# Starting a mixture-of-experts stage on 16 tiles that are already known, in one block with the attention ahead of it

### What does this kernel compute?

```python
x = L0_attn_x
x = x + _L0_attn_ref(_layernorm(x, axis=-1), ...)
x = x + _L0_ffn_ref(_layernorm(x, axis=-1), ...)     # 8 experts, one for each token
x = x + _L1_attn_ref(_layernorm(x, axis=-1), ...)
x = x + _L1_ffn_ref(_layernorm(x, axis=-1), ...)     # 8 experts, two for each token

def _L1_attn_ref(x, context, Wq, Wk, Wv, Wout, bout):
    ...
    sim = jnp.einsum('hid,hjd->hij', qh, kh) * SCALE
    mean = jnp.mean(sim, axis=-1, keepdims=True)
    sim = (sim - mean) * ATTN_MATRIX_SCALE + mean
    attn = jax.nn.softmax(sim, axis=-1)
    out = jnp.einsum('hij,hjd->hid', attn, vh)
    ...
    return jnp.einsum('bni,iq->bnq', out, Wout) + bout

def _L1_ffn_ref(x, router_w, w1_w, w1_b, w2_w, w2_b, wg_w, wg_b):
    B, S, D, F, E, K = (4, 256, 128, 512, 8, 2)
    probs = jax.nn.softmax(jnp.einsum('bsd,ed->bse', x, router_w), axis=-1)
    token_probs, probs_idx = jax.lax.top_k(probs, K)
    gates = jnp.sum(token_probs[..., None] * jax.nn.one_hot(probs_idx, E, dtype=x.dtype), axis=-2)
    ...
        y = jax.nn.gelu(jnp.einsum('bsd,fd->bsf', x, wgw) + wgb, approximate=False)
        h = y * (jnp.einsum('bsd,fd->bsf', x, w1w) + w1b)
        out = jnp.einsum('bsf,df->bsd', h, w2w) + w2b
        return (acc + out * g[..., None], None)
```

### What does the change do?

The last attention pair is taken out of the loop. In it, VectorE makes a first list from the rows of the first 6 pairs: 16 tiles that are full, whatever the last two pairs bring. The second expert stage is no block of its own any more: each engine goes from its last attention unit into the stage, which begins with these 16 tiles, their rows and weights loaded while the last pair still runs. The routing of the last pair, its scatters and the list of the other 23 tiles are spread over the first 12 tiles of the stage, as pieces called with the tile's number; the lists are read into registers in parts. The list of experts, in both stages, is packed eight to a word of 24 bits, and each engine takes an expert out of its word by a shift and a mask for each tile. In the second stage the weighting of a tile's result by its gate goes from VectorE to ScalarE. The diff is cut to this, most of it without the lines that are only moved or indented.

```diff
-PICKS = 13
+EARLY = 16
+PACK = 8
+STARTS = ((0, 4), (4, 10), (10, 16), (16, 19), (19, 25), (25, 32), (32, 39))
...
+                for k in range(PACK):
+                    pool.memset(place8[:, k:k + 1], float(E ** k))
...
+            def second(ctx, last):
+                return experts(nc, ctx, expert_sems, chain, bank, 1, X, C, (a["w1b"], u2, c1, c2, a["wgb"], cg), expert_i, slots[1], byrow[1],
+                               s_ffn1, 64, out, s_out, start_i, last)
...
+def pack(dve, chain, place8, ef, words, table, lo, n):
+
+    fields = ef[:, 0:n].rearrange("p (w k) -> p w k", k=PACK)
+    chain.run(dve, dve.tensor_tensor(fields, fields, mid_col(place8[:, :], n // PACK), ALU.mult))
+    chain.run(dve, dve.tensor_reduce(words[:, 0:n // PACK], fields, AX.X, ALU.add))
+    chain.run(dve, dve.tensor_copy(table[:, lo // PACK:(lo + n) // PACK], words[:, 0:n // PACK]))
...
+class Last:
+
+
+    def __init__(self, s_table, s_sc, early_landed, rows_landed):
+        self.s_table, self.s_sc, self.early_landed, self.rows_landed = s_table, s_sc, early_landed, rows_landed
+        self.tensor = self.scalar = self.vector = self.gpsimd = None
...
-        def picks(eng, table, name, most, batch, ahead):
-
-            found = []
-
-            def pick(i):
-                while i >= len(found):
-                    lo = len(found)
-                    regs = [eng.alloc_register(f"{name}{layer}_{lo + j}") for j in range(min(batch, NT - lo))]
-                    eng.load(regs, table[0:1, lo:lo + len(regs)])
-                    found.extend(nc.snap(r).with_bounds(min_val=0, max_val=most) for r in regs)
-                return found[i]
-
-            pick(ahead)
-            return pick
...
+    def load(eng, table, name, lo, hi, first):
+
+        if last is not None:
+            eng.wait_ge(last.s_table, 2 if first < EARLY else 3)
+        regs = [eng.alloc_register(f"{name}{layer}_{j}") for j in range(lo, hi)]
+        eng.load(regs, table[0:1, lo:hi])
+        return regs
+
+    def picks(eng):
+
+        words = []
+
+        def pick(i):
+            w = i // PACK
+            if w >= len(words):
+                hi = EARLY // PACK if last is not None and i < EARLY else (NT - 1) // PACK + 1
+                words.extend(nc.snap(r).with_bounds(min_val=0, max_val=E ** PACK - 1)
+                             for r in load(eng, expert_i, "expert", len(words), hi, i))
+            return nc.snap((words[w] >> 3 * (i % PACK)) & (E - 1)).with_bounds(min_val=0, max_val=E - 1)
+
+        pick(0)
+        return pick
+
+    def first_rows(eng):
+
+        found = []
+
+        def pick(i):
+            if i >= len(found):
+                lo, hi = next(s for s in STARTS if s[0] == i)
+                found.extend(nc.snap(r).with_bounds(min_val=0, max_val=slots.shape[0] - P)
+                             for r in load(eng, start_i, "start", lo, hi, i))
+            return found[i]
+
+        pick(0)
+        return pick
+
+    def table(eng):
+
+        return picks(eng)
...
+    def sync(sp):
+        start = first_rows(sp) if start_i is not None else None
+        e = picks(sp)
+        for i in range(NT):
+            if i >= XS_N:
+
+                sp.wait_ge(s_sc[i % 4], 16 * (rounds(4, i % 4) + (i - XS_N) // 4 + 1))
+                sp.wait_ge(s_yg, T0 + i - XS_N + 1)
+            if last is not None and i in (0, EARLY):
+
+                sp.wait_ge(last.s_sc, last.rows_landed if i else last.early_landed)
+            src = slots[i * P:(i + 1) * P, :] if start_i is None else slots[bass.ds(start(i), P), :]
+            sp.dma_start(xs[i % XS_N][:, :], src).then_inc(s_xs[i % XS_N], 16)
+            own = e(i)
+            if gated:
+                if i >= W_N:
+                    sp.wait_ge(s_ha, T0 + i - W_N + 1)
+                sp.dma_start(WG[i % W_N][:, :], wg[:, bass.ds(own * F, F)]).then_inc(s_ew[i % W_N], 16)
+            if i >= W_N:
+                sp.wait_ge(s_hb, T0 + i - W_N + 1)
+            sp.dma_start(W1[i % W_N][:, :], w1[:, bass.ds(own * F, F)]).then_inc(s_ew[i % W_N], 16)
...
+        def result(i):
+            own = e(i)
+            pe.wait_ge(s_rb, T0 + i + 1)
+            pe.wait_ge(s_ra, T0 + i + 1)
+            if i >= 2:
+                pe.wait_ge(s_yb, T0 + i - 1)
+            for t in range(FT):
+                last = pe.matmul(BY[i % 2][:, 0:D], hT[i % 2][:, t * P:(t + 1) * P], w2[:, bass.ds(own * F + t * D, D)],
+                                 start=(t == 0), stop=(t == FT - 1))
+            last.then_inc(s_y, 1)
...
+        pe.wait_ge(s_w, w_count)
+        turn(0)
+        first_half(0)
+        if last is not None:
+            last.tensor(pe, -1)
+        turn(1)
+        second_half(0)
+        for i in range(NT):
+            first_half(i + 1)
+            turn(i + 2)
+            second_half(i + 1)
+            if last is not None:
+                last.tensor(pe, i)
+            result(i)
...
+        def weighed(i):
+
+            act.wait_ge(s_yb, T0 + i + 1)
+            landed(act, i)
+            act.activation(y[i % 4][:, :], y[i % 4][:, :], ACT.Copy, scale=xs[i % XS_N][:, GATE:GATE + 1]).then_inc(s_yg, 1)
+
+        act.wait_ge(s_w, w_count)
+        turned(0)
+        turned(1)
+        bent(0)
+        for i in range(NT):
+            turned(i + 2)
+            bent(i + 1)
+            if last is not None:
+                last.scalar(act, i)
+            if gated and i:
+                weighed(i - 1)
+        if gated:
+            weighed(NT - 1)
...
+        def result(i):
+            if i >= 4:
+                dve.wait_ge(s_sc[i % 4], 16 * (rounds(4, i % 4) + i // 4))
+            dve.wait_ge(s_y, T0 + i + 1)
+            dve.tensor_tensor(y[i % 4][:, :], BY[i % 2][:, 0:D], b2[:, bass.ds(e(i) * D, D)], ALU.add).then_inc(s_yb, 1)
+            if not gated:
...
+        dve.wait_ge(s_w, w_count)
+        rest(0)
+        for i in range(NT):
+            if last is not None:
+                last.vector(dve, i)
+            rest(i + 1)
+            result(i)
...
+            take(i + 2)
+            if last is not None:
+                last.gpsimd(pool, i)
...
-            with eng.Fori(1, PAIRS_N) as tt:
+            with eng.Fori(1, PAIRS_N - 1) as tt:
                 body(tt, tt - 1)
+            body(PAIRS_N - 1, PAIRS_N - 2)
...
+        def early_use(dve):
+
+            chain.run(dve, dve.tensor_scalar(end[:, :], end[:, :], float(EARLY), None, ALU.min))
+            dve.tensor_copy(used[:, 0:1], end[:, 0:1])
+            chain.run(dve, dve.tensor_tensor(used[:, 1:E], end[:, 1:E], end[:, 0:E - 1], ALU.subtract))
+
+        def rest_use(dve):
+
+            chain.run(dve, dve.tensor_tensor(ntl[:, :], ntl[:, :], used[:, :], ALU.subtract))
+            chain.run(dve, dve.tensor_tensor(room[:, 0:E - 1], used[:, 1:E], used[:, 0:E - 1], ALU.subtract))
+
+        def rest_skip(dve):
+            chain.run(dve, dve.scalar_tensor_tensor(skip[:, 0:E - 1], room[:, 0:E - 1], float(P), skip[:, 0:E - 1], ALU.mult, ALU.add))
+            chain.run(dve, dve.tensor_scalar(room[:, E - 1:E], used[:, 0:1], float(P), None, ALU.mult))
+
+        def early_table(dve, u):
+
+            if u == 6:
+                counts(dve, P - 1)
+            if u == 7:
+                before(dve, EARLY)
+                owners(dve, 0, EARLY)
+            if u == 8:
+                skipped(dve, EARLY)
+                starts(dve, EARLY)
+                dve.tensor_copy(start_i[:, 0:EARLY], ef[:, 0:EARLY]).then_inc(s_cum, 1)
+            if u == 10:
+                early_use(dve)
+
+        def ended(tt, u):
+
+            return isinstance(tt, int) and tt == PAIRS_N - 1 and u >= UN
+
+        def at_end(tt, u, unit):
+
+            return isinstance(tt, int) and tt == PAIRS_N - 1 and u == unit
+
+        last = Last(s_cum, s_sc, 64 * (PAIRS_N - 2), 64 * PAIRS_N)
+        stage = second(ctx, last)
+
+        def late_table(dve, step):
+
+            if step == 0:
+                counts(dve, 0)
+            if step == 1:
+                rest_use(dve)
+                before(dve, LATE)
+            if step == 2:
+                owners(dve, EARLY, LATE)
+                skipped(dve, LATE)
+                rest_skip(dve)
+            if step == 3:
+                starts(dve, LATE)
+                dve.tensor_scalar(start_i[:, EARLY:NT], ef[:, 0:NT - EARLY], room[:, E - 1:E], None, ALU.add).then_inc(s_cum, 1)
...
                 load_ffn(sp, a, ffn_loads, s_ffn1)
+                stage.sync(sp)
...
+                def tail(pool, i):
+                    r = PAIRS_N - 1
+                    if i == 4:
+                        copies(r, last_rows)
+                    if 8 <= i < 12:
+                        if i == 8:
+                            planned(r)
+                        scatter(r, last_rows, (i - 8) // 2, (i - 8) % 2)
+
+                last.gpsimd = tail
+                stage.gpsimd(pool)
...
+                        if at_end(tt, u, 13):
```

(260 more changed lines are left out.)

244 lines of the change are left out of this document (58 added, 186 removed).

### Where does the old version spend its time?

The page is one execution under the profiler, slowest core; times in us unless marked ns, Lnnn a source line. Parts: engine busy times, 40 slices in busy tenths (PEclk is TensorE's granted clock), DMA queues, the critical chain, the costliest instruction groups (busy, mean ns, idle before and its releaser), DMA issues. The chain is left out here.

```text
span 721.8 us, 15976 instructions
## 1 busy us (share of the span) xinstructions
PE 613.2 (85%) x4984; PEld 510.8 (71%) x4984; DVE 434.3 (60%) x1563; ACT 318.4 (44%) x849; POOL 179.1 (25%) x249
## 2 busy tenths in 40 slices
PE   3957799899399568999999999999999229999990
PEld 2546798855299536777777777777777129999990
DVE  6589644564056358766666666666666605555553
ACT  1653353136233225655555555555555014545440
POOL 0056681005346400000102020202020313343431
PEclk9979899979789869999999999999999559999995
DMA  7179209550266270000000000000000047585835
GB/s 231 31 140 199 46 5 171 93 147 30 77 181 194 82 185 1 1 1 6 11 0 15 0 15 0 15 0 15 0 15 0 23 133 246 176 283 179 285 113 174
DMA packets 67305, 63.45 MB, mean 88 GB/s; under 512 B 18285, under 2 KB 49010, under 8 KB 66993
## 3 DMA queue, kind: packets, MB, share of 16 engines
q1 hardware_dynamic: 63728, 56.39, 30.2%
q0 software_dynamic: 3520, 6.35, 2.6%
HBM read 43.75 MB, written 19.89 MB: 88 GB/s over the span
## 5 line engine op out<-in xcount | busy, mean ns | idle before, releaser
L1503 PEld LDWEIGHTS bank<-wide,t_PT 128*128 128x128 f32 x1024 | 131.6, 191 | 54.8 <-issue 47.7
L1503 PE MATMUL bank<-wide,t_PT 128*128 128x128 f32 x1024 | 136.8, 277 | 3.1 <-DVE X L1734 2.7
L1465 PE MATMUL bank<-wide,t_xq 128*128 128x512 f32 x260 | 135.4, 604 | 0.8 <-POOL t_xq L1430 0.8
L1576 ACT ACTIVATE t_PT<-bank 128x512 f32<-128x512 f32 x128 | 76.4, 597 | 126.2 <-PE bank L1518 126.2
L1595 DVE TENSOR_REDUCE t_nmx<-bank 128x1 f32<-128x512 f32 x130 | 89.6, 689 | 54.1 <-PE bank L1465 50.0
L1550 ACT ACTIVATE t_Pr<-bank,t_nmx 128x512 f32<-128x512 f32 x129 | 88.0, 682 | 4.7 <-DVE t_nmx L1595 4.7
L1319 POOL DMA_INDIRECT byrow<-e_y,e_dst x62 | 60.5, 976 | 89.9 <-DVE e_y L1287 73.9
L1272 DVE SCALAR_TENSOR_TENSOR e_hT<-bank,c,e_hg 128x128 f32<-128x128 f32 x156 | 44.1, 344 | 59.3 <-ACT e_hg L1243 57.8
L1518 PE MATMUL bank<-C,t_Pr 128*128 128x128 f32 x512 | 77.4, 274 | 0.0
L1180 PE MATMUL bank<-e_xT,e_W 128*128 128x128 f32 x496 | 70.7, 283 | 1.3 <-DMA e_W<-in_w1a 1.3
L1442 POOL DMA_INDIRECT slots<-t_rows,plan_i x28 | 27.3, 973 | 169.5 <-DVE plan_i L1722 163.1
(11 more groups left out here) (277 smaller groups left out, 910.7 us busy)
## 6 DMA issues: line engine op xcount, KB each, us to landing
slots<-fill SPq DMA_DIRECT2D x10, 1040.0 KB, 15.8
e_WG<-in_wgb SPq DMA_DIRECT2D x39, 256.0 KB, 3.3
e_W<-in_w1b SPq DMA_DIRECT2D x39, 256.0 KB, 3.8
e_W<-in_w1a SPq DMA_DIRECT2D x23, 256.0 KB, 3.1
e_xs<-slots SPq DMA_DIRECT2D x62, 65.0 KB, 3.2
w2a<-in_w2a SPq DMA_DIRECT2D x1, 2048.0 KB, 7.5
u<-in_w2b SPq DMA_DIRECT2D x1, 2048.0 KB, 9.7
e_back<-byrow SPq DMA_DIRECT2D x4, 512.0 KB
```

Source lines behind the costliest of these rows:

```text
L1465: pe.matmul(BS[u % 4][:, :], xq[u // HEADS][:, :], Kq[:, hd, :], start=True, stop=True).then_inc(s_s, 1)
L1503: last = pe.matmul(BO[:, 0:D], PT[u % 2][:, t * P:(t + 1) * P], VW[:, u % HEADS, t, :], start=(t == 0), stop=(t == KT_N - 1))
L1576: act.activation(PT[u % 2][:, :], BT[u % 2][:, :], ACT.Copy).then_inc(s_pt, 1)
```

### How fast was the old version?

| | before |
|---|---|
| time, median of 3 | 721.11 us |
| profiled execution, its own time | 723.63 us |
| its span in the trace | 721.8 us |
| TensorE (PE) busy | 613.2 us, 85% |
| VectorE (DVE) busy | 434.3 us, 60% |
| ScalarE (ACT) busy | 318.4 us, 44% |
| GpSimd (POOL) busy | 179.1 us, 25% |
| mean granted TensorE clock | 0.92 |

### What was predicted before the run?

It saw no engine full in the gap between two TensorE-bound stages. About 36 us removed less 10 us given back left 26 us of gain, so 695 us, between 687 and 704 us.

### Faster or slower?

New time over old: 0.9603, so faster.

| | before | after |
|---|---|---|
| time, median | 721.64 us (4 runs) | 693.76 us (4 runs, 691.98 to 695.37) |
| ratio, with its 95% interval | 1 | 0.9603 (0.9565 to 0.9640) |
| profiled execution, its own time | 723.63 us | 695.37 us |
| its span in the trace | 721.8 us | 693.2 us |
| TensorE busy | 613.2 us, 85% | 606.5 us, 87% |

The account below looks back on a forecast made before the run.

Parts of the forecast that it names:

- TensorE's gap between the attention and the second expert stage: Between last attention matmul (560.5 us) and first matmul of the second expert stage (590.8): 30.3 us leave the path.
- The tile of 2.79 us: In the second expert stage: one tile takes 2.79 us, 39 tiles 108.8 us.
- The way to the other side: Shift and mask in TensorE's queue, 62 tiles: at 0.45 us each on the path, 723 us; slower had 0.04.
- Fewer register loads ahead of the first expert stage: Ahead of the first expert stage: fewer register loads save perhaps 2 us.
- The restart at the lower clock: Second expert stage after the gap: about 3.5 us of TensorE restart at lower clock go too.
- Given back: New costs of the changed second expert stage, estimated at 10 us together.
- The filling of the pipeline: Start of the new second expert stage: filling its pipeline costs 2.5 us.
- The two table loads of ScalarE: Second expert stage: two more ScalarE table loads, for softmax and back to Gelu, cost 1.3 us each.
- The second reading of the lists: Middle of the second expert stage: reading registers a second time costs 1.5 us.
- Small pieces on VectorE: Second expert stage: some 45 small VectorE operations don't all fit beside 1.7 us of work per tile, costing 2.5 us.
- router and rank matmuls: Last pair's router and rank matmuls, now beside the second expert stage's tiles, cost 1 us.

### Why was the prediction right in its sum, and where its terms were not?

The prediction was 695 us (687 to 704), faster with 0.95; measured were 693.76 us, and 27.9 us less than before, where it had 26.

- **Main cause: TensorE's gap between the attention and the second expert stage is gone.** The prediction named it as 30.3 us without TensorE work, and that it leaves the path whole. The traces have 30.37 us before and -2.05 us after (the stage's first matmul at 554.67 us starts ahead of the end of the last attention matmul at 556.72), so 32.4 us. Two parts of the change make it. The list of 16 tiles with its loads during the attention, in one block, is the larger with 17.4 us: with these kept and the last pair's routing, scatters and list put ahead of the stage instead of into its first 12 tiles, the gap was 12.95 us and the kernel took 701.8 us. Spreading that work over the 12 tiles takes the other 15.0 us off the path and costs 7.6 us in the stage. How the 17.4 us divide between the early list, its loads and the missing end of a block isn't shown.
- **The tile of 2.79 us stays.** Right: it is 2.79 us in the steady part after the change. The way to the other side, a shift and a mask on TensorE's path in each of 62 tiles, didn't come: with the packed list alone in the kernel before, the time was 721.12 us, 0.9992 (0.9963 to 1.0021) of the kernel before.
- **Fewer register loads ahead of the first expert stage, 2 us.** The traces show 0.5 us of it: from the last scatter to the first load of that stage they have 4.7 us before (189.27 to 193.97) and 4.2 us after (187.70 to 191.92). The packed list alone made no difference that can be told, though its interval reaches to 2.7 us faster. The stretch ahead of the attention is 3.4 us shorter after, but four profiled executions of kernels that are alike up to there had it from 254.13 to 257.21 us, so it is not put down to the change.
- **The restart at the lower clock, 3.5 us.** The direction was right, the size too high: the steps of the stage before were 2.3 us above 2.79 together. The prediction took the stage's length less 39 tiles of 2.79 us; that also holds the last tile, which takes 5.0 us from its WG matmuls to its end before and after, so 2.2 us of it don't go. After the change the clock is 1.00 from the stage's start. The prediction had the stage's last matmul before the change end at 703.1 us; it was 704.1.
- **Given back, 10 us.** The sum holds: the steps of the stage are 10.1 us above pace. Its parts do not. The filling of the pipeline was put at 2.5 us; the first two steps are 1.8 us above pace. The two table loads of ScalarE were put at 2.6 us; they take 1.28 us each, but the step that holds them is only 1.3 us above pace, as ScalarE has room beside the tile (busy 24.66 us of 40 in the steady part). The Trainium skill, ScalarE: Activation LUTs, section "What ACT_TABLE_LOAD costs", has a load of about 1.28 us and a drain of about 1.38 us for each change of set. By an estimate from that page, the two changes would take 5.3 us of ScalarE. The trace agrees on the load and shows no such drain: ScalarE's last Gelu before the change ends at 575.68 us, the load runs from 575.70 to 576.98, and the exponential starts at 576.99; here the measured 1.28 us a change is what counts. The second reading of the lists was put at 1.5 us for registers; the first tile of the late list came 3.0 us late, and the cause was the last pair's rows: with their four scatters issued at once instead of one in each of four tiles, its step was 2.79 us (in one execution). Small pieces on VectorE were put at 2.5 us, router and rank matmuls at 1 us; the router's steps are 2.5 us above pace and the rank's 0.7, and these two terms can't be parted there, as TensorE's wait of 1.03 us is for VectorE.
- **What the prediction left out: the gate's weighting moves from VectorE to ScalarE.** The sum has no term for it. With the weighting put back on VectorE the kernel took 700.75 us, 0.9723 (0.9680 to 0.9766) of the time before, against 0.9603 (0.9565 to 0.9640) for the whole change. The steady tile was 2.79 us there too, with VectorE busy 22.77 us of 40, or 1.6 us a tile, where the prediction had 1.7. The stage was 4.0 us longer: 2.3 us around the router, where TensorE waited for VectorE 1.82 us instead of 1.03 and the granted clock behind it was 0.68; 0.7 us at the first tile of the late list; the rest in other tiles that carry pieces or follow them. The medians differ by 7.0 us and the profiled executions by 4.7, as the one of the changed kernel lies 1.6 us above its median and the other 0.7 us below.

So the time came out right because the gap, which is by far the largest term, was right. That the sum of what is given back was met while its parts were off in both directions is luck, and so is that a gap term 2.1 us too low met a restart term 1.2 us too high. Gap and stage make 24.6 us of the 27.9; where the other 3 us come from isn't shown. What is left in the stage is 10.1 us above pace, of which 2.7 us went when the four scatters were issued at once (a stage of 118.4 us instead of 121.1).

### What carries over to other kernels?

Look for the part of a data-dependent list that is certain early: 16 of 39 tiles were full whatever the last two pairs of token tiles brought, and starting on them in one block, with their loads under the stage before, was worth more (17.4 of the 30.4 us gap) than hiding the chain itself (15.0 us, for 7.6 us of stalls). Price the hidden chain by the tiles that carry it and not by an engine's mean load: VectorE with 1.2 us to spare in a steady tile was the engine that TensorE waited for longest there, and the weighting by the gate, 0.3 to 0.4 us more on it in a tile, cost 4.0 us of the stage, 1.6 us of them in a step at a lower clock. Then look at the first use of what the chain makes: it waited on the last transfer into memory and not on the list.

### What did the runs show of the hardware that was not expected?

- The clock can fall behind a short wait. With the weighting by the gate on VectorE, TensorE waited 1.82 us at the router instead of 1.03 and was busy 3.12 us of 5.0 instead of 3.83; the granted clock in the next 5 us was 0.68 instead of 1.00 (2.4 GHz), a mean with a part at 1.2 GHz, as eight WG matmuls took 1.92 us instead of 1.06; the fifth step took 4.79 us instead of 3.24. But a wait of 2.01 us in the same execution, at the first tile of the late list, left the clock at 1.00 in the 8 us behind it. So the length of a wait alone doesn't decide, and what does isn't shown. This is one profiled execution.
- Reading the lists of experts of both stages as 8 words instead of 62 entries on every engine that uses them, with a shift and a mask for each tile, moved the time by nothing measurable (0.9992, 0.9963 to 1.0021).
- The part ahead of the attention took between 254.1 and 257.2 us in four profiled executions of kernels that are alike up to there. A difference of 3 us in a span has to be looked for in the stretch that was changed before it is believed.
